# Who issues the broadcasts of ids in a fused embedding, product and MLP kernel

### What does this kernel compute?

```
e = stack([tbl_f[ids[:, f]] for f in 0..38], axis=1)        # 2048 x 39 x 64
delta = einsum('uf,bfe->bue', inner_w, e)                   # inner_w 128 x 39
z = sum(delta * delta, axis=-1)                             # 2048 x 128
h = concatenate([z, dense_ctx], axis=1)                     # 2048 x 144
h = maximum(h @ W_top1 + b_top1, 0.0)                       # 512
h = maximum(h @ W_top2 + b_top2, 0.0)                       # 256
y = h @ W_top3                                              # 2048 x 1
```

### What was edited?

From the second step on the broadcasts of ids are issued by ScalarE instead of SyncE. Those of the first step stay on SyncE. Their place in the timetable moves from 0.4 to 1.4 units after the one-hot that frees the buffer. ScalarE runs its steps in a loop, so the DRAM address comes from a register instead of a constant. The last two iterations of that loop are written out, since the last step issues no ids.

```diff
--- before.py
+++ after.py
@@ -106,7 +106,7 @@
 READ_LAG = -0.2
 HOT_LEAD = 2.7
 HOT_AT = [at - HOT_LEAD for kind, what, at in JOBS if kind == "look" and what[1] == 0]
-IDS_LAG = 0.4
+IDS_LAG = 1.4
 IDS_AT = [HOT_AT[k - IDR] + IDS_LAG if k >= IDR else HOT_AT[k - IDR + PAIRS] - EG + IDS_LAG for k in range(PAIRS)]
 
 
@@ -281,8 +281,8 @@
                     sp.dma_start(idx[k][:, :], ids[bass.ds((s * 2 + k % 2) * TB, TB), :]).then_inc(idx_in[k], 16)
 
                 def load_ids(s, k):
-                    if s > 0 or k >= IDR:
-                        sp.wait_ge(hot, s * PAIRS + k - IDR + 1)
+                    if k >= IDR:
+                        sp.wait_ge(hot, k - IDR + 1)
                     for rows in WIDE:
                         sp.dma_start(idh[k % IDR][rows, :, :, :].rearrange("p d q b -> p (d q b)"),
                                      ids16[k * STEPS + s, :].partition_broadcast(rows.stop - rows.start)
@@ -356,8 +356,6 @@
                     if in_range(s):
                         todo += [(TURN_AT[h][u] + STACK_LAG, "restack", h * UNITS + u) for h in range(SIDES) for u in range(UNITS)]
                         todo += [(DENSE_AT, "load dense", 0)]
-                    if in_range(s, last=STEPS - 2):
-                        todo += [(IDS_AT[k], "load ids", k) for k in range(PAIRS)]
                     if in_range(s, last=STEPS - 3):
                         todo += [(IDX_AT, "load idx", 0)]
                     return todo
@@ -366,8 +364,6 @@
                     for k, name, n in timetable(rows, s):
                         if name == "restack":
                             restack(s + k, n)
-                        elif name == "load ids":
-                            load_ids(s + k + 1, n)
                         elif name == "load dense":
                             load_dense(s + k)
                         else:
@@ -546,6 +542,13 @@
                         act.wait_ge(mlp_done, at_mlps(s) + 2)
                     act.activation(dense[:, :], dense_f[:, :], ACT.Copy).then_inc(dense_high, 1)
 
+                def load_ids(s, k):
+                    act.wait_ge(hot, s * PAIRS + k - IDR + 1)
+                    for rows in WIDE:
+                        act.dma_start(idh[k % IDR][rows, :, :, :].rearrange("p d q b -> p (d q b)"),
+                                      ids16[bass.ds(k * STEPS + s, 1), :].rearrange("o n -> (o n)").partition_broadcast(rows.stop - rows.start)
+                                      ).then_inc(idh_in[k % IDR], 16)
+
                 def square(s, h, quad):
                     act.wait_ge(projected, at_quads(s, h) + quad + 1)
                     part = quad // 2
@@ -577,6 +580,8 @@
                             todo += [(TURN_AT[h][u] + HIGH_LAG, "high half", (h, u)) for u in range(UNITS)]
                             todo += [(QUAD_AT[h][q] + SQUARE_LAG, "square", (h, q)) for q in range(QUADS)]
                         todo += [(DENSE_AT + DENSE_HIGH_LAG, "dense high", 0)]
+                    if in_range(s, last=STEPS - 2):
+                        todo += [(IDS_AT[k], "load ids", k) for k in range(PAIRS)]
                     if in_range(s, first=1, last=STEPS):
                         todo += [(at + JOB_LAG + READ_LAG, "read mlp", n) for n, at in mlp_jobs(s)]
                     return todo
@@ -589,6 +594,8 @@
                             square(s + k, *n)
                         elif name == "dense high":
                             dense_half(s + k)
+                        elif name == "load ids":
+                            load_ids(s + k + 1, n)
                         else:
                             read_mlp(s + k, n, JOBS[n][1], (p + k) % 2)
 
@@ -617,7 +624,9 @@
                 step(0, 0)
                 for k in range(2):
                     act.wait_ge(stored[k], 16)
-                supersteps(act, step, 1, STEPS - 2)
+                supersteps(act, step, 1, STEPS - 4)
+                step(STEPS - 3, 1)
+                step(STEPS - 2, 0)
                 step(STEPS - 1, 1)
                 step(STEPS, 0)
```

### What did one profiled run look like?

One profiled execution on the slowest core, in us unless ns is written; L12 is line 12 of the kernel. 1 busy time (PEld: TensorE's weight loads), 2 busy tenths in 40 slices (PEclk: granted clock), 3 DMA queues, 4 the chain that ended last, 5 costly groups with the idle time before them and its releaser, 6 DMA issues.

```text
span 546.3 us, 9968 instructions
## 1 busy us (share of the span) xinstructions
PE 443.7 (81%) x3376; PEld 387.2 (71%) x3376; DVE 435.2 (80%) x668; ACT 223.1 (41%) x312; POOL 355.9 (65%) x343
## 2 busy tenths in 40 slices
PE   0566879796999799967999779967999689967656
PEld 0566768785887688856888679866888678855435
DVE  2899859898879978868979987977989898967631
ACT  2542234243444353433444444442534444457432
POOL 6788877777777777777777777777777775000000
PEclk9987989798999989987999999997999999978577
DMA  6863388767866687748876687758666797355610
GB/s 178 215 192 106 95 223 227 208 191 212 222 194 186 195 233 192 212 110 223 208 206 189 197 233 198 201 143 225 208 198 182 212 223 203 124 169 192 198 39 1
DMA packets 67604, 100.51 MB, mean 184 GB/s; under 512 B 15750, under 2 KB 22554, under 8 KB 67548
## 3 DMA queue, kind: packets, MB, share of 16 engines
q1 hardware_dynamic: 56696, 88.61, 55.2%
q0 software_dynamic: 10752, 11.03, 10.1%
q10 hardware_dynamic: 100, 0.16, 0.1%
HBM read 36.31 MB, written 0.16 MB: 67 GB/s over the span
## 4 chain that ended last, share of the span: by engine, by line
PE 30%; DVE 25%; DMA 17%; issue 12%; SPq 12%; ACT 3%; DVEq 1%; ACTq 0%
PE side L430 15%; DMA xs<-xl 12%; DVE onehot L636 10%; SPq L338 7%; DVE z_part L661 5%; PE delta L489 5%; DVE x_all L655 4%; PE turned L475 4%; DMA dense_f<-dense_t 3%; PE side L447 3%; SPq L287 3%; DVE xl L643 2%; ACT sq L555 2%; PE side L455 2%; SPq L346 2%
## 5 line engine op out<-in xcount | busy, mean ns | idle before, releaser
L388 POOL DMA_INDIRECT x_all<-tbl,idx x336 | 355.2, 1057 | 103.6 <-issue 101.2
L430 PE MATMUL side<-table,onehot 125*128 125x192 bf16 x2496 | 243.4, 258 | 39.8 <-DVE table L713 18.8
L430 PEld LDWEIGHTS side<-table,onehot 125*128 125x128 bf16 x2496 | 216.8, 103 | 64.6 <-issue 46.4
L489 PE MATMUL delta<-xs,ws 117*128 117x512 f32 (+1 forms) x272 | 120.7, 486 | 51.3 <-DMA xs<-xl 38.5
L661 DVE TENSOR_REDUCE z_part<-sq 128x128 f32<-128x2048 f32 x64 | 146.1, 2282 | 16.1 <-ACT sq L555 15.6
L555 ACT ACTIVATE sq<-delta 128x1024 f32<-128x1024 f32 x128 | 128.3, 1022 | 24.3 <-PE delta L489 23.2
L636 DVE TENSOR_SCALAR onehot<-idh,row_no 125x1024 bf16<-125x1024 f16 x312 | 132.1, 487 | 6.4 <-DMA idh<-ids 6.4
L541 ACT ACTIVATE xh<-turned 117x512 fp32r<-117x512 f32 x96 | 53.9, 561 | 200.2 <-PE turned L475 200.0
L655 DVE TENSOR_REDUCE x_all<-side 128x128 f32<-128x384 f32 x144 | 76.3, 550 | 56.8 <-PE side L430 49.0
L489 PEld LDWEIGHTS delta<-xs,ws 117*128 117x128 f32 x272 | 52.3, 211 | 69.0 <-DMA xs<-xl 28.5
L475 PEld LDWEIGHTS turned<-ident,x_all 128*117 128x117 f32 x352 | 86.2, 310 | 3.3 <-DVE xl L643 1.3
(11 more groups left out here) (29 smaller groups left out, 69.2 us busy)
## 6 DMA issues: line engine op xcount, KB each, us to landing
xs<-xh SPq DMA_DIRECT2D x160, 234.0 KB
xs<-xl SPq DMA_DIRECT2D x80, 234.0 KB
idh<-ids SPq DMA_DIRECT2D x72, 224.0 KB
x_all<-tbl,idx POOLq DMA_INDIRECT x336
xs<-xh SPq DMA_DIRECT2D x32, 117.0 KB
x_all<-tbl SPq DMA_DIRECT2D x12, 224.0 KB
idh<-ids SPq DMA_DIRECT2D x72, 26.0 KB
xs<-xl SPq DMA_DIRECT2D x16, 117.0 KB
```

Of the source, the lines that this page charges most:

```text
L388: pool.indirect_dma_start(x_slots[k][:, f, 0:E], None, tables[f], bass.IndirectOffsetOnAxis(idx[k][:, f:f + 1], 0),).then_inc(gathered[k], 16)
L430: mm = pe.matmul(side[n % 2][:, q * PARTS * E:(q + 1) * PARTS * E], onehot[k % OHR][:, c, q, h * TB:(h + 1) * TB], table[k][:, q, c, :, :] ...
L489: mm = pe.matmul(bank[:, :, m * size:(m + 1) * size], ws[:, :], xs[i % XS][:, j, 0:size * TB].rearrange("p (b g) -> p b g", g=size), start ...
```

### How long did it take before?

| | us |
|---|---|
| median of 3 runs | 548.07 (547.33 to 549.03) |
| profiled execution, its own time | 548.07 |
| span of the profiled execution | 546.3 |
| PE busy | 443.7 (81%) |
| weight loads (PEld) busy | 387.2 (71%) |
| DVE busy | 435.2 (80%) |
| ACT busy | 223.1 (41%) |
| POOL busy | 355.9 (65%) |

### Faster or slower?

Slower: a run takes 1.3% more time than it did.

| | us |
|---|---|
| before, median of 10 runs | 546.5 (539.54 to 549.09) |
| after, median of 10 runs | 550.94 (547.91 to 558.82) |
| ratio, with its 95% interval | 1.0129 (1.0074 to 1.0184) |
| profiled execution after, its own time | 555.78 |
| span of the profiled execution | 554.0 |

What follows compares the result with a forecast made beforehand. It took the in-order pipeline as a whole to bound each step: about 16 us less waiting for stacks, against about 7 us more for squares and high halves, net about 9 us, giving 539 us, 8 in 10 between 528 and 551.

Steps and rivals of the forecast that it cites:

- That SyncE would lose most of its 37.6 us of waiting for one-hots: Taking 126 of 144 ids issues off SyncE removes, in the steps, most of its 37.6 us waiting for one-hots.
- That ScalarE would rarely wait for a one-hot at the later place: On ScalarE, the ids issues' later place in the order means it rarely waits for the one-hot; no us given.
- The later place had no cost of its own in the sum: The sum held only fewer waits for stacks against longer waits for squares and high halves; no term for the place.
- That about 16 us of PE's 38.5 us of waiting for stacks would go: At PE's waits for stacks, 38.5 us in 25 waits, about 16 us was expected to go.
- what SyncE's issues had of the chain, 16 us: In the chain of waits, SyncE's ids issues had 3%, 16 us, the same size as the expected gain.
- That ScalarE's issues would cost 7 us, seen as longer waits for squares and high halves: PE's 12.7 us for squares and DVE's 10.6 us for high halves grow by about 7 us together.
- The way to a slower kernel: ScalarE's issues delay the loop PE, ACT, DVE, SyncE, transfer, PE; about 553 us; slower was given 0.22.
- 14 us from a fourth of the pairs: A fourth of 63 issue pairs delays the loop by its full 0.9 us, DVE's late high halves delaying stacks: 14 us more.
- 9 us given back: In the slower case, shorter waits in SyncE give back 9 of the 14 us.

### Why was the prediction wrong?

**The main cause.** PE, ScalarE, VectorE and the stacks form a loop, and ScalarE's issues of the ids stood in it ahead of high halves and squares, which they made late. In the trace after the change, 39 of the 63 pairs of issues began 0.03 to 0.17 us after the end of the one-hot that frees their buffer: ScalarE had waited there for VectorE. A pair then took 0.80 us in the median and 60 us in all 63 (worked out from the starts and durations of the issues); 42 stood right ahead of a high half and 20 ahead of a square. Most of this time cost nothing, since the next unit was not transposed yet. But behind 10 pairs the high half or square began late, 8.6 us in all, counting those that began over 0.25 us after both the last semaphore they waited for and ScalarE's instruction before them. Each of these ten pairs had waited for its one-hot.

Two runs show that such time on ScalarE costs. With the issues on ScalarE one timetable unit earlier, where it waits longer for one-hots, 42 pairs made the next work late, by 83 us, and the kernel took 1.0437 of the original time. And with SyncE's load of gather indices moved later, 39 us of copies put on ScalarE behind the issues took the changed kernel from 1.0018 to 1.0110.

How much of the loss is ScalarE's is not settled. With SyncE's load of gather indices moved out of the way in both kernels, the changed one took 1.0018 of the original time and the other 0.9939, 0.8% apart. These two differ in the issuer and in the place of the ids, and the later place alone, with SyncE still issuing, took 1.0123, as much as the whole change.

How it reaches the end is seen at one spot of each step. Timeline of the kernel after, at the last, half-size unit of the step:

```profile
176.50 2.10 DVE L645 TENSOR_SCALAR onehot<-idh,row_no 125x1024 bf16<-125x1024 f16 x5
...
178.15 0.63 PE L471 MATMUL turned<-ident,x_all 128*117 128x128 f32 x2
...
178.77 1.51 ACTq L548 DMA_DIRECT2D idh<-ids  x2
...
180.45 0.38 ACT L537 ACTIVATE xh<-turned 117x256 fp32r<-117x256 f32 x1 [4.80 <-issue]
180.73 1.94 ACT L558 ACTIVATE sq<-delta 128x1024 f32<-128x1024 f32 x2
...
181.78 2.29 DVE L670 TENSOR_REDUCE z_part<-sq 128x128 f32<-128x2048 f32 x1 [0.49 <-ACT sq L558]
...
183.98 1.01 DVE L664 TENSOR_REDUCE x_all<-side 128x128 f32<-128x384 f32 x2
...
184.66 1.84 PEld L471 LDWEIGHTS turned<-ident,x_all 128*117 128x117 f32 x8 [0.74 <-issue]
184.66 2.03 PE L471 MATMUL turned<-ident,x_all 128*117 128x128 f32 x8 [0.43 <-DVE x_all L664]
```

and the same work in the kernel before:

```profile
172.47 2.06 DVE L636 TENSOR_SCALAR onehot<-idh,row_no 125x1024 bf16<-125x1024 f16 x5
...
174.12 0.63 PE L475 MATMUL turned<-ident,x_all 128*117 128x128 f32 x2
...
174.79 0.38 ACT L541 ACTIVATE xh<-turned 117x256 fp32r<-117x256 f32 x1 [3.25 <-PE turned L475]
...
175.07 1.94 ACT L555 ACTIVATE sq<-delta 128x1024 f32<-128x1024 f32 x2
...
176.03 0.99 SPq L287 DMA_DIRECT2D idh<-ids  x2
...
176.31 2.28 DVE L661 TENSOR_REDUCE z_part<-sq 128x128 f32<-128x2048 f32 x1
...
179.58 1.82 PE L475 MATMUL turned<-ident,x_all 128*117 128x128 f32 x8
```

The one-hot that frees the buffer ended at 178.60 after the change. ScalarE had been idle since 175.65; it issued at 178.77, just as the transposes ended. Before, the high half began 0.04 us behind the transposes (which ended at 174.75), after it 1.67 us behind (178.78 to 180.45), with the two issues in between. The squares behind it came as late. VectorE's sum, 2.29 us long, then started late and stood in front of the fill of the look-up, and PE's next transposes waited for that fill: 6.51 us from transposes to transposes instead of 5.46. Over six middle steps this unit's high half began on average 1.0 us behind its transposes, before 0.04. None of it stands as a large wait under ScalarE's name: PE's wait for squares was 13.1 us instead of 12.7. The delay is passed on by VectorE and appears as a wait for something else.

**Step by step.**

- *That SyncE would lose most of its 37.6 us of waiting for one-hots.* Right: 6.2 us were left.
- *That ScalarE would rarely wait for a one-hot at the later place.* This failed. It waited before 39 of the 63 pairs. Still the later place is the better one on ScalarE: at the old one the kernel took 1.0437 of the time, PE's wait for squares being 42.4 us.
- *The later place had no cost of its own in the sum.* That failed too: with SyncE still the issuer it took 1.0123 of the time.
- *That about 16 us of PE's 38.5 us of waiting for stacks would go.* This is the step that turned a loss into a forecast gain, and it failed. 4.5 us went; with these in place of the 16, the sum of the prediction would have been 2.5 us slower instead of 9 faster. The forecast took what SyncE's issues had of the chain, 16 us, for time that would be won. But the stacks have two other conditions, which moved up at once: a high half, which comes from ScalarE, and a free buffer of three, which PE's projections give back. SyncE's own waits for these two were 17.7 and 29.9 us before and 74.5 and 60.2 us after. It had become early, and the stacks had not. A transfer also got slower: from the end of a stack's last issue to its landing 4.02 us on average before and 4.53 after (from the semaphores in the trace, 78 stacks each). With the later place alone it was 4.34, so most of this seems to go with the place and not with the queue; it is one trace each. The Trainium skill, in "DMA: Bandwidth & Descriptors", section "Issuing engines are not separate DMA queues", says that DMAs of all issuing engines run on the same 16 DMA engines and interleave, and that issuing from several saves only time on the sequencer. The trace agrees on the sharing: SyncE's queue had 55.2% of the 16 engines before, and the two queues together 54.4% after.
- *That ScalarE's issues would cost 7 us, seen as longer waits for squares and high halves.* The rows it was looked for in, PE's wait for squares and VectorE's for high halves, grew by 0.4 us each. At the spot shown it came by way of VectorE's sums and fills. Its full size was not measured: the 0.8%, 4 us, of the two kernels with the late index load is what is left after any gain of SyncE's.
- *What else was not in the sum:* a SyncE that runs ahead of its old pace meets the next thing in its order. In the first step it came to the index load at 75.8 instead of 78.8 us, waited 5.7 us for the first gathers to land, and let the stack behind it go at 83.4 instead of 80.1 us. With that load moved 4.5 units later the changed kernel went from 1.0129 to 1.0018 of the original. The original gained 0.6% by the same move, so by these numbers 0.5% belong to the change, a part that the intervals don't tell from nothing.
- *The way to a slower kernel* named ScalarE's issues ahead of high halves and squares, passed on by VectorE, at 553 us. The trace shows this mechanism at work, and it should have had a larger chance. That 553 lies so near to what was measured is in part luck: its terms were 14 us from a fourth of the pairs and 9 us given back, where the trace has 8.6 us from ten pairs, and neither the place nor the index load was in it.

**What stays open.** How the 1.3% divides between issuer and place. In the trace of the later place alone ScalarE waited 29.8 us instead of 15.2 for the dense inputs, which SyncE loads, and PE 23.0 us for squares. That fits loads that queue behind the broadcasts, but it was not tested by itself, and after the full change the two waits were 15.9 and 13.1 us. Whether the bytes of the broadcasts have a part is open too: with them cut to a sixty-fourth and the index load late in both, the two kernels took 0.9858 and 0.9778, still 0.8% apart, but ScalarE's issues then made 23.0 us of work late instead of 7.4. Last, the mean granted clock was 0.914 in the profiled execution after and 0.925 before, and PE's same 3376 matmuls took 450.1 us instead of 443.7. Whether the clock is a cause or follows from the waits, no run tells.

### What carries over to other kernels?

A sequencer that shows a large share of the chain is not a gain of that size: ask for each item it issues which condition comes last once it is punctual, and whether that condition is another engine's output or a buffer given back. Moving issues to a compute engine that is idle half of the time costs where they stand ahead of work of the tight loop. Most of 60 us of issue time on ScalarE was free here, yet some 9 us of it made work late, and hardly any showed as a wait for ScalarE. An issue that waits for a semaphore holds up what stands behind it, and the list of waits may put that wait under another name: compare the start of each issue with the end of what it waits for. And an engine made faster runs into the next wait in its order: look at what stands behind it before the move.

### What did the hardware show that I had not expected?

Whose queue a broadcast is in made no difference that shows to what its bytes cost. Cutting the broadcasts to a sixty-fourth gained 1.6% with SyncE's queue (0.9939 to 0.9778) and 1.6% with ScalarE's (1.0018 to 0.9858), each plus or minus 0.6; I had expected the separate queue to gain more. The landing of a stack fell with it from 4.14 to 3.23 us on SyncE's side and from 4.51 to 3.39 on ScalarE's. The issue itself did not take the same time each time: 353 ns in the median on ScalarE, but up to 1641.
